# Causal mask of the second layer's attention: from a matrix product on TensorE to a select on GpSimd

### Which function is being tuned?

```python
att = jnp.einsum('bhqd,bhkd->bhqk', q, k) * scale
causal = jnp.tril(jnp.ones((T, T), dtype=bool))
att = jnp.where(causal[None, None], att, -jnp.inf)
sink_col = jnp.broadcast_to(sinks.reshape(1, H, 1, 1), (B, H, T, 1))
att = jnp.concatenate([sink_col, att], axis=-1)
att = jax.nn.softmax(att, axis=-1)[..., 1:]
y = jnp.einsum('bhqk,bhkd->bhqd', att, v)
```

### What was edited?

The product that opens the scores by key with the mask goes (the one by query stays). After the exponentials of a tile, POOL writes zeros over those in which the key comes later than the query, in place, and the weighing of the values waits for that.

```diff
+            def choose_earlier(t):
+                p, n, k = key(1, t)
+                pool.wait_ge(L["exp_done"], k + 1)
+                nc.gpsimd.affine_select(e[p][0:n, :, :, 0:n].rearrange("k r c q -> k (r c) q"),
+                                        e[p][0:n, :, :, 0:n].rearrange("k r c q -> k (r c) q"),
+                                        pattern=[[0, H], [1, n]], base=0, channel_multiplier=-1,
+                                        compare_op=ALU.is_ge, fill=0.0).then_inc(L["chosen"], 1)
+
             def heads_attention(l):
                 if l == 1:
                     rotate(0)
                 for t in range(TILES + 1):
+                    if l == 1 and t:
+                        choose_earlier(t - 1)
                     if l == 1 and t + 1 < TILES:
                         rotate(t + 1)
...
                 pe.wait_ge(L["q2_done"], k + 1)
-                if l == 1:
-                    masked(causal_k[0:m, 0:n], m, n)
                 for c in range(HC):
                     for r in range(QUADS):
                         quad = slice(HP * r, HP * (r + 1))
-                        last = mm(scores_of(m, n)[:, r, c], kT[p][quad, c, 0:m], qT[p][quad, c, 0:n], l == 0, True)
+                        last = mm(scores_of(m, n)[:, r, c], kT[p][quad, c, 0:m], qT[p][quad, c, 0:n])
                 last.then_inc(L["scoreT_mm"], 1)
 
             def weigh_values(l, t):
                 p, n, k = key(l, t)
                 pe.wait_ge(L["exp_done"], k + 1)
+                if l == 1:
+                    pe.wait_ge(L["chosen"], t + 1)
```

More of the change, by code:

```diff
@@ L243, in build @@
         L = sems("kept_stats kept_var rooted normed turned xnT_done qk_mm qk_copied v_mm cleared swapped roped qk_turned kqT_done "
-                 "score_mm max_done q_turned q2_done scoreT_mm exp_done v_done pv_mm oTs_done o_turned o_done o_turned2 oT_done "
+                 "score_mm max_done q_turned q2_done scoreT_mm exp_done chosen v_done pv_mm oTs_done o_turned o_done o_turned2 oT_done "
                  "proj_mm y_done normed2 turned2 xnT2_done logit_mm h_added", "_l")
```

### What did one profiled run look like?

The page is one execution under the profiler, slowest core; times in us unless marked ns, Lnnn a source line. Parts: engine busy times, 40 slices in busy tenths (PEclk is TensorE's granted clock), DMA queues, the critical chain, the costliest instruction groups (busy, mean ns, idle before and its releaser), DMA issues.

```text
span 813.6 us, 12646 instructions
## 1 busy us (share of the span) xinstructions
PE 594.1 (73%) x4406; PEld 459.9 (57%) x4407; DVE 340.4 (42%) x892; ACT 212.0 (26%) x364; POOL 177.3 (22%) x175
## 2 busy tenths in 40 slices
PE   3878988688887730899999940288988753999940
PEld 2577877366664630577777820156666651787740
DVE  4656674445454430233333423335566351323321
ACT  2011111033443400234443400023433210444310
POOL 2034342101111077000000048412222033000024
PEclk9988785599997555799999975579999655999985
DMA  9999210340000012011111112594000001111113
GB/s 221 240 285 228 60 42 0 96 138 2 2 2 1 1 42 49 25 39 34 39 34 39 33 30 53 117 241 129 2 2 2 1 16 41 34 34 36 36 27 79
DMA packets 50276, 51.46 MB, mean 63 GB/s; under 512 B 11887, under 2 KB 43044, under 8 KB 50238
## 3 DMA queue, kind: packets, MB, share of 16 engines
q1 hardware_dynamic: 40256, 40.21, 19.1%
q0 software_dynamic: 8448, 5.59, 3.0%
q10 hardware_dynamic: 1536, 5.16, 2.2%
HBM read 38.73 MB, written 12.09 MB: 62 GB/s over the span
## 4 chain that ended last, share of the span: by engine, by line
PE 60%; DVE 12%; POOL 12%; DMA 7%; issue 6%; ACT 2%; SPq 1%; POOLq 0%; DVEq 0%; ACTq 0%
PE pm L1146 26%; PE PS L1146 22%; PE pm L1149 7%; PE PS L1149 5%; POOL xs L651 5%; POOL w L658 5%; DMA w<-in_wsh 3%; DMA w<-in_x 2%; DVE kT L834 1%; DMA xs<-xall,slot 1%; DMA w<-ys,slot 1%; DVE qT L837 1%; DVE stats L753 1%; DVE xn L807 1%; POOL small L596 1%
## 5 line engine op out<-in xcount | busy, mean ns | idle before, releaser
L1146 PE MATMUL PS<-w,xbT 97*128 (+1 forms) x344 | 123.1, 501 | 1.7 <-DVE xbT L1039 0.9
L658 POOL DMA_INDIRECT w<-ys,slot x33 | 45.6, 1382 | 269.6 <-DMA ys<-scratch 260.2
L557 ACT ACTIVATE e_store<-PS 128x384 f32<-128x384 f32 x86 | 42.1, 490 | 219.6 <-PE PS L1146 219.6
L1146 PE MATMUL pm<-w,scratch 128*128 x516 | 91.1, 326 | 2.3 <-DVE scratch L1044 2.3
L1146 PEld LDWEIGHTS PS<-w,xbT 97*128 97x128 f32 (+1 forms) x344 | 63.9, 196 | 39.3 <-issue 6.3
L1146 PEld LDWEIGHTS pm<-w,scratch 128*128 128x128 f32 x516 | 82.9, 190 | 3.3 <-issue 2.7
L1149 PE MATMUL pm<-ident,xn 111*96 111x111 f32 (+1 forms) x66 | 15.0, 323 | 71.6 <-DVE xn L807 53.9
L446 ACT ACTIVATE xnT<-pm 96x222 f32<-96x222 f32 (+1 forms) x33 | 11.4, 347 | 191.8 <-PE pm L1149 191.8
L1146 PE MATMUL pm<-qkv,xnT 96*111 96x384 f32 (+7 forms) x176 | 59.2, 466 | 1.8 <-ACT xnT L446 1.8
L651 POOL DMA_INDIRECT xs<-xall,slot x33 | 44.8, 1359 | 54.8 <-DVE slot L990 45.3
L557 ACT ACT_TABLE_LOAD x43 | 55.2, 1283 | 0.8
(11 more groups left out here) (170 smaller groups left out, 974.8 us busy)
## 6 DMA issues: line engine op xcount, KB each, us to landing
w<-in_w SPq DMA_DIRECT2D x4, 2304.0 KB
w<-in_w SPq DMA_DIRECT2D x12, 768.0 KB
w<-in_x ACTq DMA_DIRECT2D x12, 420.0 KB, 7.4
xb<-xs SPq DMA_DIRECT2D x43, 96.0 KB, 1.9
ys<-scratch SPq DMA_DIRECT2D x43, 96.0 KB, 1.6
w<-in_wsh SPq DMA_DIRECT2D x5, 720.0 KB, 15.4
xs<-xb SPq DMA_DIRECT2D x1, 2496.0 KB, 9.4
xs<-xb SPq DMA_DIRECT2D x1, 1632.0 KB, 18.4
```

The costliest lines, as they stand in the source:

```text
L557: nc.scalar.activation(hb[:, half * HALF:(half + 1) * HALF], ps[0][:, half, 0:HALF], ACT.Gelu).then_inc(m["gelu_done"], 1)
L658: nc.gpsimd.indirect_dma_start(out=back[0:rows(t), j, t, :], out_offset=None, in_=ys[l], in_offset=at).then_inc(back_in[t], 16)
L1146: return nc.tensor.matmul(dst, lhsT, rhs, start=first, stop=last, skip_group_check=True)
```

### How long did it take before?

| what | value |
|---|---|
| median of 3 runs | 817.34 us (813.27 to 818.75) |
| the profiled execution: time, span | 815.39 us, 813.6 us |
| PE busy over the span | 594.1 us (73%) |
| DVE, ACT, POOL busy over the span | 340.4, 212.0, 177.3 us |
| PE busy from 550 to 575 us (layer 1's attention) | 22.89 of 25 us, clock 1.00 |
| POOL busy from 550 to 575 us | 5.39 of 25 us |
| one tile there, from one weighing of the values to the next | 9.40 us (564.43 to 573.83) |

### Did it help?

New time over old: 1.0366, so slower.

The change makes the kernel slower: 844.14 us (839.91 to 850.88), against 815.31 us (810.31 to 818.75) for the kernel before, now over four executions. The ratio is 1.0366, with a 95% interval of 1.0275 to 1.0457.

The account below looks back on a forecast made before the run. It took layer 1's chain through TensorE, VectorE and ScalarE, 9.4 us a tile, as the bound; 10 tiles paying about 2.05 us and the first gaining 0.4 add 20 us, 817 to 837; predicted 836 us, range 822 to 856.

Parts of the forecast that it names:

- The place of the select: POOL, layer 1: select waits behind the previous tile's root, starts about 564.5, so TensorE waits for all of it.
- The gain of the removal: TensorE's chain, layer 1: four mask products fewer per tile, 0.74 us, of which about 0.4 us saved, 4 us in 11 tiles.
- The length of the select: POOL, 111x1332 elements: estimated 2.3 us, between 3.3 us by the two-input product and 1.8 us by the memset.
- The allowance of 0.15 us for the hand-over: Between the select's end on POOL and TensorE going on: some 0.15 us added to the wait per tile.
- TensorE's clock: TensorE, layer 1: no term in the prediction, which named no clock change and gave it no size.
- the prediction's own sum: Layer 1: last 10 tiles each pay 2.3 + 0.15 - 0.4 = about 2.05 us, the first gains 0.4: 20 us in all.

### Why the time came out within the range, by two errors that partly offset each other

The main cause of the slower time is the place of the select in POOL's program. It stands behind the root of the tile before, which waits for that tile's output; so the select starts when TensorE already needs its result, and TensorE idles 1.43 us in front of most tiles' weighing and then runs part of the tile at half clock. With nothing changed but the order of these two on POOL, a full tile fell from between 11.4 and 12.9 us to 9.03 us, the clock was 1.00 from the second tile on, and the kernel took 818.52 us, level with the kernel before (ratio 1.001, 0.9966 to 1.0054), where the change had taken 844.14 us.

Point by point (the stage is the layer's attention, from the first weighing of the values to the last):

- **The place of the select was right.** The prediction had the select held up behind the root of the tile before, with TensorE waiting for all of it. In a tile of the trace after, the exponential ends at 564.79 us, the root runs from 566.52 for 0.62 us, and the select starts only then, at 567.10, 2.3 us behind the exponential. The weighing follows at 568.61, 0.10 us behind the select's end.
- **The gain of the removal was right in the full tiles.** It forecast 0.4 of the mask's 0.74 us per tile, because the rope's sum comes next. With the mask gone and no select at all, a full tile took 9.03 us instead of 9.40: 0.37 us. At the start the removal gave nothing back: with the mask products gone the clock reached 1.00 some 8 us later than before, the way to the first weighing took 2.1 us longer, and the first tile took 0.8 us more than the others. Three of the four traced kernels without the mask products had this late clock and one had not, so its cause stays open.
- **The length of the select was wrong.** The estimate of 2.3 us, between what a two-input product and a memset of POOL take per element, was too long: it took 1.41 us. It reads one tensor, not two, and costs 1.06 ns per element of a row against the product's 2.51 (2.41 us for 960). The Trainium skill, page "GPSIMD Engine Reference", section "4.1 Engine selection", says that GpSimd is about half as fast as VectorE at two-input elementwise operations and roughly at line rate with one input; the two rows agree that the second input is dear, as far as two different operations can show it. The allowance of 0.15 us for the hand-over was too much as well: with the gap filled by products, so that the clock stayed up, the tile was 1.45 us longer than without a select (10.48 against 9.03), 0.04 more than the select.
- **TensorE's clock was left out, and this step failed.** The sum took every product at the speed of the kernel before. In the trace after, the granted clock falls to 0.50 soon behind the gap, and the stage ran at a mean of 0.79 instead of 1.00. When TensorE ran seven useless products in the gap, the wait stayed, the clock was 1.00 and the stage took 101.45 instead of 117.81 us in the traced executions; by the medians of the whole kernel this gave back 10.1 us (844.14 to 834.04). The Trainium skill, page "TensorE: Matmul & The Clock Gate", section "A second HAM failure mode: psum-queue depth-cycling", tells of another kernel in which brief idling of TensorE between groups of products, often enough repeated, made its clock swing between the two levels and lowered the throughput. The trace after agrees in the swing: 1.00 in the gap, 0.50 from 570 to 573 us, and 1.00 again from 574 us.

The stage adds up so:

| step | stage us | difference |
|---|---|---|
| kernel before | 88.76 | |
| mask products gone, no select | 85.74 | -3.0 |
| the select, ahead of the root | 86.73 | +1.0 |
| the select behind the root, the gap filled with products | 101.45 | +14.7 |
| the change: the gap left idle | 117.81 | +16.4 |

The forecast of 836 us lies near the 844.14 us measured and its range holds it, yet not for its reasons. With the select's true length the prediction's own sum gives 10 x (1.41 + 0.15 - 0.4) - 0.4 = 11.2 us, about 828 us, and the clock's 16.4 us are the rest. A select thought too long stood in for a loss that wasn't seen; that the range held is luck.

The 1.0 us of the third row lies at the end of the stage. The select of the last, smaller tile (1.01 us) isn't hidden: PE waits 1.32 us before that weighing, and 0.60 us without a select. The other 0.3 us are lost before the weighing of the last full tile.

The late clock of the first tile is in the second, third and last of these rows, which cost that tile 0.8 us (9.8 us against 9.03, and 11.24 against the 10.48 of a tile with the wait at full clock); it is not in the fourth, whose first tile took 10.48 us at 1.00. So the removal gives nearer 3.8 us than 3.0, the wait costs nearer 15.5 us than 14.7, and the clock behind the gaps nearer 15.6 us than 16.4.

### What carries over to other kernels?

Work moved to an idle engine takes its place in that engine's program; look at what the instruction ahead of it waits for, before counting the engine's idle time as room. A wait put into a stage where TensorE runs at full clock is to be priced twice: by its length, and by the products behind it at half clock if the clock falls. Whether the clock is part of a loss can be seen cheaply: fill the gap with products whose result is overwritten, and compare the granted clock.

### What did the runs show of the hardware that was not expected?

Gaps of 1.43 us per tile were enough to bring TensorE's granted clock to 0.50 for part of each full tile behind such a gap, though TensorE was busy for 8.7 to 11.1 us of these tiles of 11.4 to 12.9 us. In the tile that began at 568.61 us the fall came about 1.4 us after the gap had ended, with TensorE at work. The same gap doesn't always do so: with the mask products kept, the clock stayed at 1.00 through the whole tile behind the first gap (10.91 us) and fell only behind the second (0.84, then 0.76 and 0.75). With 0.39 us left of the gap, the clock stayed at 1.00 in all full tiles.
